# A selective-scan tower on one core: an eight-slot drive ring, products four slots ahead of the scans, and later dt and silu steps

**Profile.** How to read it: one execution, slowest core, us unless ns; L and a number is a source line. 1 busy time by engine, 2 the same in 40 slices (tenths; PEclk the granted TensorE clock), 3 DMA queues, 4 the chain that set the end, 5 groups by cost and what they waited for, 6 DMA issues and landing times.

```text
span 6850.3 us, 244736 instructions
## 1 busy us (share of the span) xinstructions
PE 5860.6 (86%) x97840; PEld 4586.3 (67%) x97840; DVE 5077.1 (74%) x4051; ACT 3626.1 (53%) x6620; POOL 4694.6 (69%) x1545
## 2 busy tenths in 40 slices
PE   6698888888988888888888888888888888869789
PEld 5576666666766666666666666666666666657577
DVE  1297877888988888888888888888888888731221
ACT  0265555555655555555555555556555555434344
POOL 0287878778888888788888888888888888700000
PEclk8698999989999999999999999999999999879889
DMA  8687777777887877778877777788787778700000
GB/s 230 180 254 222 234 225 229 233 228 237 259 250 244 247 238 240 236 240 253 246 240 241 240 238 241 240 255 253 243 249 244 243 240 244 228 10 4 15 3 4
DMA packets 618403, 1438.87 MB, mean 210 GB/s; under 512 B 205241, under 2 KB 304514, under 8 KB 606466
## 3 DMA queue, kind: packets, MB, share of 16 engines
q1 hardware_dynamic: 617362, 1423.32, 67.5%
HBM read 1296.66 MB, written 126.21 MB: 208 GB/s over the span
## 4 chain that ended last, share of the span: by engine, by line
POOL 23%; issue 22%; PE 21%; DMA 11%; DVE 9%; SPq 8%; ACT 5%; ACTq 0%; DVEq 0%; POOLq 0%
POOL ring L1542 21%; DMA ring<-dtx_home 9%; DVE big L1388 8%; SPq L406 6%; PE ps L928 4%; PE ps L619 3%; PE ps L919 3%; ACT ps L1047 3%; PE ps L660 3%; PE ps L677 3%; PE ps L578 1%; POOL dt L1548 1%; SPq L413 1%; POOL lo L1564 1%; PE ps L844 0%
## 5 line engine op out<-in xcount | busy, mean ns | idle before, releaser
L1388 DVE TENSOR_TENSOR_SCAN big<-ps,ring 128x780 f32<-128x780 f32 (+2 forms) x2688 | 4652.8, 1788 | 609.3 <-ACT ps L1047 547.4
L1542 POOL TENSOR_TENSOR ring<-ring,bcin 128x2080 f32<-128x2080 f32 x1024 | 4351.2, 4257 | 951.6 <-DMA ring<-dtx_home 948.9
L1047 ACT ACTIVATE ps<-ps 128x780 f32<-128x780 f32 (+2 forms) x2688 | 2192.0, 816 | 1758.1 <-PE ps L660 1748.1
L677 PE MATMUL ps<-big,cw 128*22 128x64 f32 x66560 | 2562.2, 304 | 10.5 <-DVE yg L1394 2.9
L660 PE MATMUL ps<-dtr,aw 19*128 19x130 bf16 (+2 forms) x19072 | 1530.1, 214 | 727.3 <-DVE big L1388 541.6
L677 PEld LDWEIGHTS ps<-big,cw 128*22 128x22 f32 x66560 | 1826.1, 117 | 279.4 <-issue 55.3
L660 PEld LDWEIGHTS ps<-dtr,aw 19*128 19x128 bf16 x19072 | 1058.0, 95 | 1344.2 <-DVE big L1388 916.2
L619 PE MATMUL ps<-pack,wl 128*128 128x130 f32 (+3 forms) x2048 | 417.6, 367 | 30.9 <-DMA pack<-x_home 17.7
L619 PEld LDWEIGHTS ps<-pack,wl 128*128 128x128 f32 x2048 | 358.8, 264 | 71.3 <-issue 39.0
L1036 ACT ACTIVATE hi<-dt 128x260 bf16<-128x260 f32 x128 | 53.9, 421 | 578.1 <-POOL dt L1548 578.1
L1513 DVE SCALAR_TENSOR_TENSOR ring<-ps,ring 104x128 f32<-104x128 f32 x320 | 90.1, 344 | 363.4 <-PE ps L928 363.4
(11 more groups left out here) (182 smaller groups left out, 3669.6 us busy)
## 6 DMA issues: line engine op xcount, KB each, us to landing
ring<-dtx_home SPq DMA_DIRECT2D x4096, 260.0 KB, 4.2
dtr<-dt_home SPq DMA_DIRECT2D x1536, 48.8 KB
zx_home<-pack SPq DMA_DIRECT2D x128, 462.0 KB, 6.1
zxin<-zx_home SPq DMA_DIRECT2D x128, 330.0 KB, 4.5
big<-in_x SPq DMA_DIRECT2D x48, 784.0 KB, 10.4
bcin<-zx_home SPq DMA_DIRECT2D x128, 132.0 KB, 5.1
dtx_home<-dtx SPq DMA_DIRECT2D x128, 130.0 KB, 4.9
pack<-x_home SPq DMA_DIRECT2D x129, 65.0 KB, 4.5
```

Source lines behind the costliest of these rows:

```text
L677: mm = nc.tensor.matmul(ys[32 * (st % 4):32 * (st % 4) + RW, at * HD:(at + 1) * HD], cw[:, RW * t + RW - 2 - 2 * k:RW * t + 2 * RW - 2 - 2 ...
L1047: nc.scalar.activation(unit_ring(u), unit_ring(u), ACT.Exp).then_inc(a_ready, 1)
L1388: nc.vector.tensor_tensor_scan(states[b][:, unit_cols(u)], unit_ring(u), ring[:, unit_cols(u)], 0.0, ALU.mult, ALU.add).then_inc(scanned, 1)
L1542: nc.gpsimd.tensor_tensor(at, at, row, ALU.mult).then_inc(b_ready, 1)
```

**Timings so far.**

| what | value |
|---|---|
| measured, median of 3 runs | 6867.99 us (6855.05 to 6869.07) |
| the profiled execution's own time | 6852.09 us |
| its span | 6850.3 us |
| PE busy | 5860.6 us, 86% |
| DVE busy | 5077.1 us, 74% |
| POOL busy | 4694.6 us, 69% |
| ACT busy | 3626.1 us, 53% |
| scans (L1388) | 2688, 4652.8 us, mean 1788 ns; idle before them 609.3 us, most of it after ACT L1047 |
| drive products (L1542) | 1024, 4351.2 us, mean 4257 ns; idle before them 951.6 us, nearly all after the drive loads |
| idle of ACT before `hi` (L1036) | 578.1 us, after POOL `dt` (L1548) |
| drive loads (L406) | 4096 transfers of 260.0 KB, 4.2 us to landing |

**Reference program.**

```python
def _mamba_block(x, in_w, cw, cb, xw, dw, db, alog, dvec, ow, g, b):
    xz = x @ in_w                      # batch 64, 65 tokens, 128 -> 2 x 256 channels
    xm, z = jnp.split(xz, 2, axis=-1)
    lhs = xm.transpose(0, 2, 1)
    conv = jax.lax.conv_general_dilated(lhs, cw, ..., feature_group_count=D_INNER)   # 4 taps
    xc = jax.nn.silu(conv.transpose(0, 2, 1) + cb)
    Bp, Cp = jnp.split(xc @ xw, 2, axis=-1)
    dt = jax.nn.softplus(xc @ dw + db)
    A = -jnp.exp(alog)                 # 256 channels x 64 states

    def step(h, inp):
        xt, dtt, Bt, Ct = inp
        h = jnp.exp(dtt[..., None] * A) * h + (dtt * xt)[..., None] * Bt[:, None, :]
        y = jnp.einsum('bdn,bn->bd', h, Ct) + dvec * xt
        return (h, y)
    ...
    y = ys.transpose(1, 0, 2) * jax.nn.silu(z)
    out = y @ ow
    return _layer_norm(out + x, g, b)
```

**Change tried.**

- The ring holds eight slots, one for each slot of a step (the former separate buffer `spare` becomes a part of it). A slot's load for the next step waits only for this step's scans of the same slot. Each slot has a semaphore of its own.
- GpSimd makes the product of a slot four slots ahead of the slot that is being scanned, not two; `rest` and `low` (the subtractions behind hi and mid) come one slot later.
- On ScalarE `hi` moves from the end of a step (after unit 19) to the next step (after unit 3), `mid` from unit 7 to 9, and the silu pieces of z by one unit.
- On VectorE `conv_x` comes after unit 5, not 4, and `silu_z` after unit 9, not 8. On TensorE `in_z` comes after unit 8's fill and sums, not after unit 7's.
- On SyncE the order of loads and stores follows the new ring, and the three loads of a quarter of the dt rows become one with a repeated source.

```diff
--- before.py
+++ after.py
@@ -51,6 +51,8 @@
 HD = 64
 SLOT = 16
 SC = SLOT * GT
+SLOTS = 2 * HD // SLOT
+AHEAD = SLOTS // 2
 UNITS = [7, 7, 6, 6, 6, 7, 7, 6, 6, 6, 7, 7, 6, 6, 6, 6, 6, 5, 5, 5, 5]
 NU = len(UNITS)
 UB = 10
@@ -90,8 +92,8 @@
 
         big = sb("big", [128, 2 * HD * GT])
         states = [big[:, b * HD * GT:(b + 1) * HD * GT] for b in range(2)]
-        ring = sb("ring", [128, HD * GT])
-        spare = sb("spare", [128, 2 * SC])
+        ring = sb("ring", [128, 2 * HD * GT])
+        spare = ring[:, HD * GT:HD * GT + 2 * SC]
         cw = sb("cw", [128, GT * RW + RW])
         dtr = sb("dtr", [128, 32 * GT], BF16)
         aw = sb("aw", [128, 32, 128], BF16)
@@ -170,7 +172,7 @@
 
         wb_ld, wc_ld, wa_ld, wn_ld = sem("wb_ld"), sem("wc_ld"), sem("wa_ld"), sem("wn_ld")
         aw_ld = [sem(f"aw_ld{q}") for q in range(4)]
-        dtx_ld = [sem(f"dtx_ld{k}") for k in range(HD // SLOT)]
+        dtx_ld = [sem(f"dtx_ld{k}") for k in range(SLOTS)]
         dtr_ld = [sem(f"dtr_ld{q}") for q in range(4)]
         bc_ld, zx_ld, px_ld = sem("bc_ld"), sem("zx_ld"), sem("px_ld")
         pack_st, dtx_st, x_st = sem("pack_st"), sem("dtx_st"), sem("x_st")
@@ -233,15 +235,14 @@
             return psf[:, at:at + UNITS[u] * GT]
 
         def unit_cols(u):
-            at = first_of(u) % HD * GT
-            return slice(at, at + UNITS[u] * GT)
+            return slice(first_of(u) * GT, (first_of(u) + UNITS[u]) * GT)
 
         def units_to(d):
 
             return unit_with(d - 1) + 1
 
         def slot(ap, k):
-            return ap[:, k % 4 * SC:(k % 4 + 1) * SC]
+            return ap[:, k * SC:(k + 1) * SC]
 
         def layer_steps(run, loop):
 
@@ -398,21 +399,19 @@
 
             def load_drive(s, k):
                 row = sp.snap(s)
-                sp.wait_ge(scanned, s * NU + (units_to((k - 3) * SLOT) + NU if k >= 4 else units_to((k + 5) * SLOT)))
+                need(sp, scanned, s * NU + units_to((k + 1) * SLOT))
                 for half in range(2):
                     d, n = k * SLOT + half * SLOT // 2, SLOT // 2 * GT
-                    at = k % 4 * SC + half * n
+                    at = d * GT
                     for e in range(2):
                         sp.dma_start(ring[e:128:2, at:at + n],
                                      dtx_home[ds(row, 1), e, d:d + SLOT // 2, :]
-                                     .rearrange("o d t -> o (d t)").broadcast_to([NST, n])).then_inc(dtx_ld[k % 4], 16)
+                                     .rearrange("o d t -> o (d t)").broadcast_to([NST, n])).then_inc(dtx_ld[k], 16)
 
             def load_dt(s, q):
                 row = sp.snap(s)
-                for k in range(3):
-                    sp.dma_start(dtr[32 * q + 6 * k:32 * q + 6 * k + 6, :],
-                                 dt_home[ds(row, 1), :, 32 * q:32 * q + 32, :]
-                                 .rearrange("o r d t -> (o r) (d t)")).then_inc(dtr_ld[q], 16)
+                rows = dt_home[ds(row, 1), :, 32 * q:32 * q + 32, :].rearrange("o r d t -> o r (d t)")
+                sp.dma_start(dtr[32 * q:32 * q + KD - 1, :], rows.broadcast_to([3, 6, 32 * GT])).then_inc(dtr_ld[q], 16)
 
             def load_bc(s, par):
                 row = sp.snap(s)
@@ -438,7 +437,7 @@
                     sp.wait_ge(pack_st, 32)
                     load_bc(0, 0)
                     sp.wait_ge(dtx_st, 16)
-                    for k in range(3):
+                    for k in range(SLOTS):
                         load_drive(0, k)
                     for k in range(3):
                         sp.wait_ge(part_st[k], 16)
@@ -455,15 +454,21 @@
                     sp.wait_ge(xc_ready, 2 * NG * (L + 1))
                     load_weights(L + 1, WB, WC, wb_ld)
 
-                load_drive(s, 3)
                 if prev_pre:
                     store_dtx(s + (LEAD - 1))
-
-                load_drive(s, 4)
+                if more:
+                    sp.wait_ge(b_ready, s * 8 + 4)
+                    need(sp, cw_ready, s)
+                    load_bc(s + 1, 1 - par)
+                if has_post:
+                    need(sp, o_mm, s - 1)
+                    load_zx(s - 1)
+
                 if more:
                     for k in range(3):
                         sp.wait_ge(part_st[k], s * 16 + 32)
                     sp.wait_ge(dtx_st, s * 16 + 32)
+                    load_drive(s + 1, 0)
                     sp.wait_ge(filled, (s + 1) * NU + units_to(32))
                     if fresh:
                         load_a(L + 1, 0)
@@ -472,27 +477,21 @@
                     sp.wait_ge(bc_mm, NG * (L + 1))
                     sp.wait_ge(dt_relu, NG * (L + 1))
                     load_weights(L + 1, WC, WA, wc_ld)
-                if has_post:
-                    need(sp, o_mm, s - 1)
-                    load_zx(s - 1)
-
-                load_drive(s, 5)
                 if prev_pre:
                     store_pack(s + (LEAD - 1), (par + LEAD - 1) % 2)
+
+                if more:
+                    load_drive(s + 1, 1)
+                if prev_pre:
                     store_part(s + (LEAD - 1), 0)
+
                 if more:
-                    sp.wait_ge(b_ready, s * 8 + 1)
-                    need(sp, cw_ready, s)
-                    load_bc(s + 1, 1 - par)
-
-                load_drive(s, 6)
-                if more:
+                    load_drive(s + 1, 2)
                     sp.wait_ge(filled, s * NU + (NU + units_to(64)))
                     if fresh:
                         load_a(L + 1, 1)
                     load_dt(s + 1, 1)
 
-                load_drive(s, 7)
                 if tail_post:
                     store_x(s - 2)
                     if g == 1 and L > 0:
@@ -501,24 +500,26 @@
                     load_x(s + (LEAD + 1), (par + LEAD + 1) % 2)
 
                 if more:
-                    load_drive(s + 1, 0)
+                    load_drive(s + 1, 3)
+                    load_drive(s + 1, 4)
                     sp.wait_ge(filled, s * NU + (NU + units_to(96)))
                     if fresh:
                         load_a(L + 1, 2)
                     load_dt(s + 1, 2)
-
-                    load_drive(s + 1, 1)
                 if prev_pre:
                     store_part(s + (LEAD - 1), 1)
 
                 if more:
-                    load_drive(s + 1, 2)
+                    load_drive(s + 1, 5)
+                if prev_pre:
+                    store_part(s + (LEAD - 1), 2)
+                if more:
+                    load_drive(s + 1, 6)
                     sp.wait_ge(filled, s * NU + (NU + units_to(128)))
                     if fresh:
                         load_a(L + 1, 3)
                     load_dt(s + 1, 3)
-                if prev_pre:
-                    store_part(s + (LEAD - 1), 2)
+                    load_drive(s + 1, 7)
                 if g == 0 and L > 0:
                     sp.wait_ge(o_mm, NG * L)
                     load_weights(L, WA, WN, wa_ld)
@@ -647,7 +648,7 @@
             def fill(s, L, u):
 
                 if first_of(u) % 32 == 0:
-                    pe.wait_ge(dtr_ld[first_of(u) // 32], s * 48 + 48)
+                    pe.wait_ge(dtr_ld[first_of(u) // 32], s * 16 + 16)
                     pe.wait_ge(aw_ld[first_of(u) // 32], 16 * L + 16)
                 pe.wait_ge(scanned, s * NU + (u - 2 + NU))
                 at = u % 3 * 1024
@@ -764,11 +765,11 @@
 
                 ahead(7)
                 old_sums(17, 21)
+
+                ahead(8)
+                old_sums(21, 25)
                 if has_pre:
                     in_z(r, pr)
-
-                ahead(8)
-                old_sums(21, 25)
 
                 ahead(9)
                 old_sums(25, 29)
@@ -1122,6 +1123,8 @@
                 ahead(2)
 
                 ahead(3)
+                if prev_pre:
+                    hi(q)
 
                 ahead(4)
                 if has_pre:
@@ -1138,20 +1141,20 @@
                     sig_x(r)
 
                 ahead(7)
-                if prev_pre:
-                    mid(q)
 
                 ahead(8)
+
+                ahead(9)
                 if has_pre:
                     up_z(r)
                     exp_z(r)
-
-                ahead(9)
+                if prev_pre:
+                    mid(q)
+
+                ahead(10)
                 if has_pre:
                     log_z(r)
                     sig_z(r)
-
-                ahead(10)
 
                 ahead(11)
                 if has_post:
@@ -1186,8 +1189,6 @@
                 ahead(18)
 
                 ahead(19)
-                if has_pre:
-                    hi(r)
 
                 ahead(20)
                 if has_post:
@@ -1385,7 +1386,7 @@
                     dve.wait_ge(y_done, s * 2 + (b + 1))
                 dve.wait_ge(a_ready, s * NU + (u + 1))
                 dve.wait_ge(b_ready, s * 8 + ((first_of(u) + UNITS[u] - 1) // SLOT + 1))
```

(22 more changed lines are left out.)

**Forecast.** VectorE's scans and TensorE's fills and sums were taken to set the Mamba loop's pace. Steps of 44.0 us fall to 40.6, 435 us over 128 steps: 6868 - 435 = 6433, put at 6450 us for late transfers, range 6340 to 6640.

**Outcome.** New time over old: 0.9964, so close to no change.

The changed kernel takes 6839.91 us (median of 10 runs, 6795.14 to 6855.27), the one before 6864.47 us (10 runs); the ratio is 0.9964, 95% interval 0.9946 to 0.9981. It is faster by 0.4%, 25 us, where 418 us were forecast: clear of the noise, but under the 2% from which a kernel counts as faster.

The account below looks back on a forecast made before the run.

Parts of the forecast that it names:

- 3.4 us less in each of 128 steps: Mamba loop: a step falls from 44.0 to 40.6 us, which over 128 steps is 435 us.
- 2.3 us longer than TensorE's work in it: Mamba step: allowance left above TensorE's 38.3 us, because not all of the waits are gained, giving 40.6 us.
- The stop at hi: ScalarE, in order, stands 4.5 us a step until GpSimd adds dt; hi seven units later and earlier loads remove it.
- VectorE's 4.0 us a step for ScalarE's decays: Largest VectorE wait in a Mamba step, put down to ScalarE standing at hi, which no decay passes; should vanish.
- conv_x one unit later: VectorE's wait for the sigmoid ahead of conv_x: the move gives it 1.8 us a step, about its whole wait.
- The clock: TensorE's granted clock may fall from 0.95 towards 0.8 as its gaps close; step about 45 us; slower overall given 0.04.
- a step of 45 us: Mamba step if loads come late or TensorE's clock falls: time near 6990 us; slower overall given 0.04.
- drive loads that come late: SyncE's in-order queue: a load behind a wait comes late, step about 45 us, near 6990 us; slower overall given 0.04.
- The floor: TensorE's 38.3 us of work in a Mamba step, which bounds the step once the waits are gone.

**Why the prediction was wrong: silu_z a unit later was left out of the sum.**

The forecast was 6450 us, 3.4 us less in each of 128 steps, in a range of 6340 to 6640 us; the kernel took 6840 us, 25 us less than before. The main cause is one part of the change that the forecast did not price at all: the silu of z, and with it silu_z, one unit later (late silu_z below). With that part alone put back the kernel took 6561 us (0.959 of before, interval 0.955 to 0.962), so late silu_z costs 279 us by the times, 257 us by the ratios (0.9964 - 0.9589 of 6860 us). A second step was mis-sized and is worked out below: the forecast took a step to be 2.3 us longer than TensorE's work in it, and with silu_z in its old place it is 3.9 us longer on average.

**The stop at hi: it went, for one of the two reasons given, and was worth less than counted.** The forecast said that ScalarE's wait at hi would vanish with hi later and the drive loads earlier, and that behind VectorE's 4.0 us a step for ScalarE's decays stood this stop. Before, ScalarE stood 578 us in all at hi until GpSimd had added dt; in the changed kernel it stands 0.2 us there, and GpSimd's wait for drive loads fell from 949 to 408 us. The run with hi put back in its old place took 6825 us, with the same ratio to before as the change (0.996), and waited 8.7 us at hi, so the deeper ring and the earlier products did this, not the move of hi (which is five units, not the seven of the forecast). But VectorE's wait for the decays did not go with it: over the whole span it was 547 us before, 470 us after, and 451 us with silu_z back in its place. In a plain step (one of the 52 that run in a loop and do not stand where its body begins again) the idle time ahead of scans was 2.9 us and is 1.6 us, now ahead of unit 0; in the steps where a loop's body begins it stayed at 7.1 us.

**conv_x one unit later: right.** VectorE's 1.6 us ahead of it in a plain step went (268 us over the span before, 59 us after), and the kernel before with only conv_x and in_z later took 6724 us, 0.981 of before.

**Together: 3.4 us where no loop turns, 2.4 us on average.** With silu_z in its old place a plain step fell from 42.0 us to 38.7 us, 3.4 us. The forecast had counted this for every step; the average step fell from 44.2 to 41.7 us, so that the agreement in plain steps is in part luck. In the changed kernel the first half of a plain step, up to the scan of unit 10, is 2.0 us shorter (18.7, not 20.7 us), and from scan 11 on it is 1.5 us shorter where the clock stays full (17.5, not 19.0 us).

**Not in the sum: silu_z.** dt_product needs it, and sits on TensorE behind the fill of unit 11; the turning of the sums stands behind dt_product in program order, though it needs nothing of it, and the gate on VectorE waits for that turning between the scans of units 10 and 11. With silu_z after scan 8 this chain ran under two scans. After scan 9 only one scan is left to cover it. From the start of scan 10 to that of scan 11 it was 2.38 us with silu_z in its old place; with it late it is 3.47 us at full clock and 4.72 us at half. The forecast took the gain at conv_x and followed no wait behind silu_z. VectorE's timeline of the kernel before had the rows for it:

```profile
3458.79 0.40 DVE L1380 TENSOR_TENSOR pack<-ps,sgz 128x260 f32<-128x260 f32 x1
3459.11 3.71 DVE L1388 TENSOR_TENSOR_SCAN big<-ps,ring 128x780 f32<-128x780 f32 x2
3462.83 0.43 DVE L1394 TENSOR_TENSOR yg<-zxin,ps 128x264 f32<-128x264 f32 x1
```

There silu_z (L1380) ends at 3459.2 us, and two scans (3.71 us) stand between it and the gate (L1394), which had no idle time ahead of it.

**The clock: named as a risk, and tied to the wrong thing.** The forecast named two ways to a step of 45 us: drive loads that come late, which did not happen (GpSimd's wait for them fell, as said), and a granted clock that falls as TensorE's gaps close. It fell, from 0.92 to 0.88 on the span, but not for that: in the run with silu_z put back the gaps were closed further (TensorE idle 1.9 us in a plain step, not 2.9) and the clock was 0.93. In the kernel before with only the silu moves, hi's stop still there, it was 0.88. So the lower clock came with late silu_z, with or without the new ring. Between unit 10 and unit 16 it fell in 92 of 104 loop steps of the changed kernel, and in 31 of 104 with silu_z put back.

What the clock costs can be read inside one trace. Of the changed kernel's 52 plain steps two kept the full clock through that stretch and took 39.6 us; the other 50 took 41.7 us. With silu_z in place and the full clock it is 38.5 us. So of the 3.2 us that late silu_z costs such a step 1.1 us is the wait itself and 2.0 us goes with the halved clock (two steps are few, but the 10 at full clock behind loop turns show the same 1.1 us between the two scans). Repeated products put ahead of dt_product cut TensorE's idle time there from 1.3 to 0.5 us a step; this brought 50 us (6790 us) and left most of the low clock as it was. Which feature of the late chain lets the clock fall is therefore not settled.

The Trainium skill (TensorE: Matmul & The Clock Gate, section "A second HAM failure mode: psum-queue depth-cycling") says that short idle times between groups of matmuls, if they come often enough, can make the clock swing between its two rates. The trace agrees that no long stop is needed: TensorE stood only 1.0 us ahead of dt_product in the step where the clock then went from 1.00 to 0.50. But such an idle time is not all of it: in the run with repeated products, 48 steps had under 0.3 us of it left, and in 30 of them the clock still fell.

**Why the two halves did not add.** The silu moves alone took 6838 us and the whole change 6840 us, so the ring was worth nothing beside them, though ring and hi alone took 6702 us, 0.979 of before. Two losses meet here. Late silu_z costs 279 us with the new ring, but only 6838 - 6724 = 114 us with the old one: there the stop at hi still sets the end of the step, and from scan 11 to the end a plain step takes 19.1 us at either clock, and 19.9 us with silu_z in its old place, so a part of the delay at the gate only replaces a later wait. With the stop gone TensorE sets that half, which takes 17.5 us at full clock and 18.3 us at half. The other loss is in the 52 steps that stand first in a loop's body: 46.9 us with the silu moves alone, 47.2 us with the whole change.

**The floor: too low behind a loop's turn.** The forecast took TensorE's 38.3 us of work and 2.3 us above it for every step. But in 48 loop steps, those to which a loop has turned back, TensorE stands 3.0 to 6.1 us before its third unit, and makes in_x at half clock after it. The 52 steps that stand first in a loop's body take 5.1 us more than plain ones before and 5.7 us more after. With silu_z in place they take 45.4 us, so that kernel averages 41.7 us a step, 37.8 us of TensorE's work and 3.9 us above it, and not the 40.6 us of the forecast; its 6561 us is 111 us above the forecast number, and within the range.

**What to carry to other kernels.**

When a piece of work moves later on one engine, follow its result through every engine in program order to the next wait on the engine that sets the pace, and count how many units are left to cover that chain; a move can look free where it is made (here silu_z itself waited 0.2 us a step) and cost further on (TensorE 1.3 us at dt_product, VectorE 2.2 us at the gate). Price each move of a bundle by itself: this bundle held parts worth 146 and 142 us and one that took nearly all of it back. Where a wait on TensorE appears, compare the granted clock before and after by stretch, since the slower matmuls behind it can cost more than the wait.

**What the runs showed of the hardware.**

**The cost of the halved clock depends on the matmul.** From the start of one matmul to that of the next, at full and at half clock, in the changed kernel: fp32 matmuls of 88 to 132 columns 111 to 113 and 212 to 225 ns, the bf16 fills of 130 columns 60 and 107 ns (medians), and the fp32 sums of states (22 columns of weights, 64 moving), two thirds of all matmuls, 28.4 and 27.6 ns (means). So half-clock time that fell on the sums cost nothing here, and the turning of the sums took nearly twice as long: six matmuls (L692) took 0.90 us in one step and 1.58 us in another.

**A loop's turn.** TensorE's timeline at a turn of the changed kernel:

```profile
3477.40 0.96 PE L678 MATMUL ps<-big,cw 128*22 128x64 f32 x20
3482.80 0.84 PE L661 MATMUL ps<-dtr,aw 19*128 19x130 bf16 x7 [4.44 <-DVE big L1389]
3483.57 2.08 PE L620 MATMUL ps<-pack,wl 128*128 128x130 f32 x8
```

The profile names a scan as what ended the 4.44 us, but that fill needs only the scan of three units before, which had ended at 3476.7 us. The stop is at the place where the loop's body begins again, and not in the plain steps. Four of the 52 steps at that place are entered from the straight code ahead of the loop, without a turn back: none of these has the stop, and all 48 others have one of 3.0 to 6.1 us (a step of 47.7 us, against 42.3 us for the four). So it goes with the turn back; no run took the turn out, and what in it takes the time is not shown. Behind it the clock was 0.50 from 3482.8 to 3486.2 us, and the first in_x product took 2.08 us for 8 matmuls, the next, at full clock, 1.16 us. The Trainium skill (TensorE: Matmul & The Clock Gate, section "HAM oscillation — how this bites in real kernels") says that a wait between groups of matmuls can throttle the engine again, so that the next group starts at half rate; here the trace agrees.
